# Row maxima shared by two or four heads, leaf solves spread over four column strips, and 512 mask matmuls left out

## The chip, the cores and the metric

The program runs on one core of one Trainium2 chip. The metric is the device time of one execution in microseconds. Before the change three runs took 2957.36, 2958.76 and 2963.85 us; the median is 2958.76 us.

## The reference, cut to what matters

Four layers work one after the other on an activation of 4 x 1024 rows by 256 columns: a linear attention, a gated feed-forward layer, a softmax attention with a triangular solve, and a mixture of experts. The change lies in the third. Its core is:

```python
logits = einsum('bhqd,bhkd->bhqk', q, k) * scale
probs = softmax(logits + causal_mask, axis=-1)
L = eye(s) - tril(probs, -1)
rhs = diagonal(probs)[..., None] * v
A = solve_triangular(L, rhs, lower=True)
```

There are 4 batches with 16 heads of 16 columns each, and 1024 rows per sequence. Row i of A is the weighted v of row i plus the sum of probs[i, j] times A[j] over all j < i. So a row block needs the solved rows of all blocks ahead of it.

## The kernel before, in words

The softmax attention is `softmax_and_solve`. It works on 16 row blocks p: 8 blocks of 128 rows for batches 0 and 1 (p = 0 to 7) and 8 for batches 2 and 3 (p = 8 to 15). A block handles 32 heads (`HEADS2`: 16 heads of two batches). Its row width is W = (p % 8 + 1) * 128 keys. For one block there are these tasks:

- `measure`, one per head: PE multiplies queries by keys into a PSUM room (`room(t)`, three rooms of 1024 columns, `ROOMS`), adds the causal bias with a matmul of `bias_b` (L1366), DVE takes the row maximum (`row_max`, L1175), ACT takes the exponential in place with its row sum (`sum_exp`, L1297).
- `log` and `turn_shift`: from maximum and sum comes one shift per row and head, which DMAs add as three more rows to the queries (`shift_rows`).
- `own` (four tasks of 8 heads): the transposed scores of the block with itself (L1380), again with a bias matmul (L1382), exponentiated by ACT into `own_T` (L1315).
- `past` and `next`, with `products` and `gather`: the transposed scores against earlier blocks (L1392), exponentiated (L1321, L1326), times the solved rows (L1405, L1417).
- `leaves`: DVE transposes (L1211) bring the four 32x32 triangles of each head to GpSimd, which inverts them in 31 steps of two operations (L1161, L1165). `inverse` is the DVE transpose back (L1217).
- `leaf` (q = 0 to 3) and `partial` (q = 0 to 2), the chain of the solve: `solve_leaf` multiplies the 32 rows of strip q of every head by the inverse (L1434, 32 matmuls of 32x32 by 16), DVE copies the result to `a_sb` (`keep_rows`, L1261), `partial` multiplies the solved rows by the next strip's probabilities (L1441, 32 matmuls), and DVE adds the result to the right side (`right_side`, L1256). Both write `ps_g` at the partitions of strip q.

In the trace each float32 matmul has two records, so a burst of 32 matmuls shows as x64.

The order is written out by `solve_plan`, one list that all engines follow, each taking its part in that order. `begin` lists the tasks ahead of block 0 and of block 8; `fill(p)` lists the work for the next blocks (`own` and `scored` of p + 1, `measured` of p + 2), and `chain(p)` the solve of block p. The chain's events are put between the units of `fill` by their number: the first leaf after unit 6, the others at even counts over the rest. `leaves` of block p + 1 follows unit 7. A room is free again when its exponential is done (`free`).

## Time and profile before

| what | us |
|---|---|
| median of three runs | 2958.76 |
| the profiled execution | 2961.01 |
| its span, first to last instruction | 2959.2 |
| the softmax attention with its solve, from 872 to 2311 us of the span | 1439 |
| TensorE (PE) busy over the span | 2449.7 |
| VectorE (DVE) busy | 1380.7 |
| ScalarE (ACT) busy | 1025.7 |
| GpSimd (POOL) busy | 855.7 |

The profile is of one execution. Busy times are sums over one engine, with overlapping records counted once. PE and PEld are the matmuls and the weight loads of TensorE. In rows of the timeline, brackets give the idle time of that engine ahead of the row and what ended it. PEclk is the granted TensorE clock as a share of 2.4 GHz.

### The profile page before, as it was taken

What the parts mean: (1) busy time and instruction counts of PE and PEld (TensorE: products, weight loads), DVE (VectorE), ACT (ScalarE), POOL (GpSimd) and SP (SyncE); (2) the same over time, 40 slices, a digit from 0 to 9 for tenths busy, and PEclk for the clock granted to TensorE, in tenths of its full rate; (3) what the DMA queues carried; (4) which work ended last, traced back from release to release, by engine and by line L of the source; (5) the groups of instructions that cost most, each with busy time, mean ns of one, the idle gap of its engine ahead of it and who ended that gap; (6) DMA issues with size and microseconds to landing.
All of it is one profiled execution on the core that took longest, in us unless ns stands there. A gap on an engine that the chain in (4) does not pass through costs nothing. (4 is left out here: it accounts for less than half of the span.)

```text
span 2959.2 us, 51219 instructions
## 1 busy us (share of the span) xinstructions
PE 2449.7 (83%) x20920; PEld 1678.9 (57%) x20920; DVE 1380.7 (47%) x2802; ACT 1025.7 (35%) x1954; POOL 855.7 (29%) x1440
## 2 busy tenths in 40 slices
PE   7988699956554788888887588888888789999996
PEld 4666456533322666566575466655657656666664
DVE  5777533335454445544523554455452524333442
ACT  2222111112134455545643344555553212112110
POOL 2444211124224444441340653334314300000000
PEclk9999899978765555666675556666757789999998
DMA  2000000021761101000053111010000220000001
GB/s 78 1 1 1 33 1 0 0 76 64 122 103 12 13 12 13 2 13 13 8 66 38 12 12 13 12 12 2 2 2 2 63 68 1 1 0 0 0 0 57
DMA packets 92504, 68.59 MB, mean 23 GB/s; under 512 B 56483, under 2 KB 83619, under 8 KB 92163
## 3 DMA queue, kind: packets, MB, share of 16 engines
q1 hardware_dynamic: 88736, 59.08, 10.3%
q10 hardware_dynamic: 3555, 6.49, 1.7%
q8 instruction: 156, 2.56, 0.4%
q14 instruction: 57, 0.47, 0.1%
HBM read 43.99 MB, written 20.97 MB: 22 GB/s over the span
## 5 line engine op out<-in xcount | busy, mean ns | idle before, releaser
L1297 ACT ACTIVATE att_ps_s<-att_ps_s,att_neg_max 128x256 f32<-128x256 f32 (+7 forms) x512 | 364.7, 712 | 355.6 <-DVE att_neg_max L1175 351.9
L1363 PE MATMUL att_ps_s<-k_all,att_q_blk 96*128 96x512 bf16 (+3 forms) x768 | 315.4, 493 | 122.4 <-ACT att_ps_s L1297 98.9
L1175 DVE TENSOR_REDUCE att_neg_max<-att_ps_s 128x1 f32<-128x256 f32 (+7 forms) x512 | 368.0, 754 | 83.3 <-PE att_ps_s L1366 78.3
L1161 POOL TENSOR_TENSOR att_outer<-att_leaf,att_inverse 128x31 f32<-128x31 f32 (+15 forms) x496 | 249.5, 503 | 318.5 <-DVE att_leaf L1211 280.8
L1434 PE MATMUL att_ps_g<-att_rhs,att_inverse_T 32*32 32x16 f32 x4096 | 243.9, 209 | 43.2 <-DVE att_inverse_T L1217 37.8
L1165 POOL TENSOR_TENSOR att_inverse<-att_inverse,att_outer 128x31 f32<-128x31 f32 (+15 forms) x496 | 266.3, 537 | 38.9
L1434 PEld LDWEIGHTS att_ps_g<-att_rhs,att_inverse_T 32*32 32x32 f32 x4096 | 237.2, 145 | 60.1 <-DVE att_inverse_T L1217 40.9
L1811 PE MATMUL moe_ps_y<-moe_w,moe_hT 128*128 128x256 f32 x1152 | 263.8, 382 | 3.1 <-DVE moe_hT L1698 3.1
L1811 PEld LDWEIGHTS moe_ps_y<-moe_w,moe_hT 128*128 128x128 f32 x1152 | 220.4, 192 | 65.2 <-issue 32.5
L1709 DVE SCALAR_TENSOR_TENSOR moe_acc<-moe_ps_y,moe_comb,moe_acc 128x256 f32<-128x256 f32 x256 | 106.2, 477 | 289.7 <-PE moe_ps_y L1811 289.7
L1795 PE MATMUL moe_ps_h<-moe_xT,moe_w 128*128 128x512 f32 x512 | 232.8, 598 | 0.0
L1321 ACT ACTIVATE att_probs<-att_ps_s 128x1024 f32<-128x1024 f32 x168 | 170.9, 1023 | 176.2 <-PE att_ps_p L1405 115.0
L1363 PEld LDWEIGHTS att_ps_s<-k_all,att_q_blk 96*128 96x128 bf16 x768 | 69.7, 116 | 264.0 <-ACT att_ps_s L1297 212.3
L1392 PE MATMUL att_ps_s<-att_q_blk,k_all 99*128 99x128 bf16 x1792 | 180.6, 268 | 17.7 <-DVE att_rhs L1248 11.4
L1753 ACT ACTIVATE moe_hT<-moe_ps_h 128x512 f32<-128x512 f32 x128 | 69.5, 595 | 353.9 <-PE moe_ps_h L1795 288.5
L1405 PE MATMUL att_ps_p<-att_probs,a_sb 128*16 128x128 f32 x2688 | 145.1, 351 | 48.3 <-DVE att_u_T L1225 33.0
L1392 PEld LDWEIGHTS att_ps_s<-att_q_blk,k_all 99*128 99x128 bf16 x1792 | 141.4, 121 | 61.6 <-issue 32.0
L1153 POOL MEMSET att_inverse<- 128x1024 f32 x16 | 15.2, 951 | 517.5 <-DVE att_inverse_T L1217 507.7
L1441 PEld LDWEIGHTS att_ps_g<-a_sb,x_sb 32*32 32x32 f32 (+2 forms) x3072 | 153.1, 144 | 18.1 <-issue 15.0
L1261 DVE COPY a_sb<-att_ps_g 32x512 f32<-32x512 f32 x64 | 44.0, 687 | 252.6 <-PE att_ps_g L1434 252.6
L1441 PE MATMUL att_ps_g<-a_sb,x_sb 32*32 32x16 f32 (+2 forms) x3072 | 158.2, 205 | 2.4 <-DVE a_sb L1261 2.3
L1366 PE MATMUL att_ps_s<-att_bias_b,att_eye_b 128*128 128x128 bf16 x512 | 154.9, 305 | 0.0
(216 smaller groups left out, 3783.4 us busy)
## 6 DMA issues: line engine op xcount, KB each, us to landing
qk_parts<-rot_stage SPq DMA_DIRECT2D x8, 1536.0 KB, 5.9
att_q_blk<-qk_parts SPq DMA_DIRECT2D x192, 64.0 KB, 4.3
k_all<-qk_parts ACTq DMA_DIRECT2D x24, 256.0 KB, 23.6
k_all<-qk_parts SPq DMA_DIRECT2D x24, 256.0 KB, 9.4
x_rest<-x_sb SPq DMA_DIRECT2D x1, 4096.0 KB, 18.3
x_sb<-x_rest SPq DMA_DIRECT2D x8, 512.0 KB, 4.3
moe_w<-in_L_ffn_w SPq DMA_DIRECT2D x16, 256.0 KB, 5.4
out_x<-x_sb SPq DMA_DIRECT2D x4, 1024.0 KB, 8.4
```

The costliest lines, as they stand in the source:

```text
L1161: pool.tensor_tensor(t, leaf[:, k + 1:LEAF, k].unsqueeze(2).broadcast_to([P, below, w]), inverse[:, k, 0:w].unsqueeze(1).broadcast_to([P, ...
L1165: pool.tensor_tensor(inverse[:, k + 1:LEAF, 0:w], inverse[:, k + 1:LEAF, 0:w], t, ALU.add).then_inc(m["leaf_step"], 1)
L1175: dve.tensor_reduce(neg_max[:, t.p % 2, t.a:t.a + 1], room(t)[:, 0:W], AX, ALU.max, negate=True).then_inc(m["maxed"], 1)
L1297: act.activation(room(t)[:, 0:W], room(t)[:, 0:W], ACT.Exp, bias=neg_max[:, t.p % 2, t.a:t.a + 1], accum_out=total[:, t.p % 2, t.a:t.a + 1 ...
L1321: act.activation(probs[:, PAST[t] % 2], room(t), ACT.Exp).then_inc(m["expd"], 1)
L1363: mm = pe.matmul(room(t)[:, c:c + w], q_blk[0:KROWS, p % 3, n, :], k_all[0:KROWS, n, c:c + w], start=True, stop=not own)
L1366: mm = pe.matmul(room(t)[:, W - P:W], eye_b[:], bias_b[:], start=False, stop=True)
L1392: mm = pe.matmul(room(t)[:, at:at + P], k_all[:, h0 + x, (j0 + y) * P:(j0 + y + 1) * P], q_blk[:, t.p % 3, h0 + x, :], start=True, stop=True)
L1434: mm = pe.matmul(ps_g[r, h, :], inverse_T[r, :, h], rhs[r, h, :], start=True, stop=True)
L1441: mm = pe.matmul(ps_g[r2, h, :], own_T[p % 2][0:(q + 1) * LEAF, h, r2], a_of(p, p % NB, h)[0:(q + 1) * LEAF], start=True, stop=True)
L1795: mm = pe.matmul(ps_h[:, e % 2, k2, :], w, xT[:, b, k, :], start=(k == 0), stop=(k == KC - 1))
L1811: mm = pe.matmul(ps_y[:, i, :], hT[:, e % 2, k, i * P:(i + 1) * P], w_2[:, e, k, :], start=(k == 0), stop=(k == KC - 1))
```

## The change

For row blocks with p % 8 = 0 and 1 four heads share a room, with 2 and 3 two heads; from 4 on it stays at one head. The matmuls stay one per head (and bias), DVE takes one maximum over all heads of the room, and ACT takes one exponential per head. `ps_g` is split in two halves: `leaf_of(c)` for the leaf results and `side_of(c)` for the right sides. Head h now writes to partitions 32c to 32c + 31 with c = h % 4, where before it wrote to the partitions of strip q. The right side is put into PSUM by four matmuls with the identity (`eye`) ahead of a leaf, and `partial` accumulates onto it; DVE then copies, and no longer adds. Copies of both kinds become four instructions, one per column strip. The bias matmul of `own` is gone: what it masked is not read by the leaves, nor by `partial`.

```diff
--- before.py
+++ after.py
@@ -926,13 +926,19 @@
 SLOTS = 2
 
 
+def heads_at_once(p):
+
+    return (4, 4, 2, 2, 1, 1, 1, 1)[p % TPB]
+
+
 def solve_plan():
 
 
 
 
     def measured(p):
-        return [Task("measure", p, h) for h in range(HEADS2)]
+        n = heads_at_once(p)
+        return [Task("measure", p, h) for h in range(0, HEADS2, n)]
 
     def own(p):
         return [Task("own", p, g) for g in range(4)]
@@ -964,8 +970,8 @@
 
         units = measured(p) + [Task("log", p)]
         ahead = measured(p + 1)
-        units += ahead[:3] + [Task("turn_shift", p)] + ahead[3:12] + own(p) + ahead[12:15] + [Task("leaves", p)]
-        return units + ahead[15:] + [Task("log", p + 1), Task("turn_shift", p + 1)]
+        units += ahead[:1] + [Task("turn_shift", p)] + ahead[1:4] + own(p) + ahead[4:5] + [Task("leaves", p)]
+        return units + ahead[5:] + [Task("log", p + 1), Task("turn_shift", p + 1)]
 
     def fill(p):
         i = p % TPB
@@ -1050,7 +1056,7 @@
         u_T = sb("u_T", [P, 8, P])
         rhs = sb("rhs", [P, HEADS2, HD])
         ps_s = ps("ps_s", [P, ROOMS, SEQ])
-        ps_g = ps("ps_g", [P, HEADS2, HD])
+        ps_g = ps("ps_g", [P, 4, 8, HD])
         ps_p = ps("ps_p", [P, SLOTS, P])
         names = ("const_ready", "scored", "maxed", "expd", "multiplied", "past_taken", "gathered", "u_added",
                  "u_turned", "logged", "shifted", "shift_turned", "split_step", "parts_ready", "shift_in",
@@ -1062,6 +1068,14 @@
         KQ = KROWS + 3
         STEPS = 2 * (LEAF - 1)
         plan = solve_plan()
+
+        def leaf_of(c):
+
+            return ps_g[c * LEAF:(c + 1) * LEAF, 0]
+
+        def side_of(c):
+
+            return ps_g[c * LEAF:(c + 1) * LEAF, 1]
 
         def completed(t):
 
@@ -1170,9 +1184,10 @@
             @blk.vector
             def _(dve):
                 def row_max(t):
-                    W = (t.p % NB + 1) * P
+                    W, n = (t.p % NB + 1) * P, heads_at_once(t.p)
                     dve.wait_ge(m["scored"], SCORED[t])
-                    dve.tensor_reduce(neg_max[:, t.p % 2, t.a:t.a + 1], room(t)[:, 0:W], AX, ALU.max,
+                    dve.tensor_reduce(neg_max[:, t.p % 2, t.a:t.a + n],
+                                      room(t).rearrange("p (n w) -> p n w", n=n)[:, :, 0:W], AX, ALU.max,
                                       negate=True).then_inc(m["maxed"], 1)
 
                 def make_shift(p):
@@ -1253,13 +1268,17 @@
                 def right_side(p, q):
                     r = rows_of(q)
                     dve.wait_ge(m["partial_done"], p * 3 + q)
-                    dve.tensor_tensor(rhs[r], ps_g[r], rhs[r], ALU.add).then_inc(m["rhs_ready"], 1)
+                    for c in range(4):
+                        last = dve.tensor_copy(rhs[r].rearrange("p (g c) d -> p c g d", c=4)[:, c], side_of(c))
+                    last.then_inc(m["rhs_ready"], 1)
 
                 def keep_rows(p, q):
                     r = rows_of(q)
                     dve.wait_ge(m["rows_done"], p * 4 + q + 1)
-                    dve.tensor_copy(a_half(p)[r], ps_g[r].rearrange("p h d -> p (h d)")
-                                    ).then_inc(m["rows_copied"], 1)
+                    for c in range(4):
+                        last = dve.tensor_copy(a_half(p)[r].rearrange("p (g c d) -> p c g d", c=4, d=HD)[:, c],
+                                               leaf_of(c))
+                    last.then_inc(m["rows_copied"], 1)
 
                 dve.tensor_copy(eye_b[:], eye).then_inc(m["const_ready"], 1)
                 dve.tensor_copy(bias_b[:], const["causal_bias"]).then_inc(m["const_ready"], 1)
@@ -1292,10 +1311,13 @@
                 measured = 0
 
                 def sum_exp(t, n):
-                    W = (t.p % NB + 1) * P
+                    W, step = (t.p % NB + 1) * P, SEQ // heads_at_once(t.p)
                     act.wait_ge(m["maxed"], n)
-                    act.activation(room(t)[:, 0:W], room(t)[:, 0:W], ACT.Exp, bias=neg_max[:, t.p % 2, t.a:t.a + 1],
-                                   accum_out=total[:, t.p % 2, t.a:t.a + 1]).then_inc(m["expd"], 1)
+                    for k in range(heads_at_once(t.p)):
+                        out, h = room(t)[:, k * step:k * step + W], t.a + k
+                        last = act.activation(out, out, ACT.Exp, bias=neg_max[:, t.p % 2, h:h + 1],
+                                              accum_out=total[:, t.p % 2, h:h + 1])
+                    last.then_inc(m["expd"], 1)
 
                 def logarithm(p):
                     act.wait_ge(m["expd"], LAST["measure", p])
@@ -1350,20 +1372,22 @@
                         pe.wait_ge(m[name], value)
 
                 def measure(t):
-                    p, n = t.p, t.a
-                    W = (p % NB + 1) * P
-                    if n == 0:
+                    p = t.p
+                    W, step = (p % NB + 1) * P, SEQ // heads_at_once(p)
+                    if t.a == 0:
                         pe.wait_ge(q_loaded[p % 3], (p // 3 + 1) * 16 * NSLOT * 2)
-                    if p % NB == 0 and n % 8 == 0:
-                        pe.wait_ge(k_loaded[n // 8], (p // NB + 1) * 16 * NSLOT)
+                    if p % NB == 0 and t.a % 8 == 0:
+                        pe.wait_ge(k_loaded[t.a // 8], (p // NB + 1) * 16 * NSLOT)
                     free(t)
-                    for c in range(0, W, 512):
-                        w = min(512, W - c)
-                        own = c + w == W
-                        mm = pe.matmul(room(t)[:, c:c + w], q_blk[0:KROWS, p % 3, n, :],
-                                       k_all[0:KROWS, n, c:c + w], start=True, stop=not own)
-                        if own:
-                            mm = pe.matmul(room(t)[:, W - P:W], eye_b[:], bias_b[:], start=False, stop=True)
+                    for k in range(heads_at_once(p)):
+                        out, h = room(t)[:, k * step:k * step + W], t.a + k
+                        for c in range(0, W, 512):
+                            w = min(512, W - c)
+                            own = c + w == W
+                            mm = pe.matmul(out[:, c:c + w], q_blk[0:KROWS, p % 3, h, :],
+                                           k_all[0:KROWS, h, c:c + w], start=True, stop=not own)
+                            if own:
+                                mm = pe.matmul(out[:, W - P:W], eye_b[:], bias_b[:], start=False, stop=True)
                     mm.then_inc(m["scored"], 1)
 
                 def turn_shift(t):
@@ -1377,9 +1401,8 @@
                     pe.wait_ge(m["shift_in"], 48 * (p + 1))
                     for h in range(8):
                         out = room(t)[:, h * P:(h + 1) * P]
-                        pe.matmul(out, k_all[:, 8 * t.a + h, i * P:(i + 1) * P], q_blk[:, p % 3, 8 * t.a + h, :],
-                                  start=True, stop=False)
-                        mm = pe.matmul(out, bias_b[:], eye_b[:], start=False, stop=True)
+                        mm = pe.matmul(out, k_all[:, 8 * t.a + h, i * P:(i + 1) * P], q_blk[:, p % 3, 8 * t.a + h, :],
+                                       start=True, stop=True)
                     mm.then_inc(m["scored"], 1)
 
                 def scores(t):
@@ -1430,16 +1453,23 @@
                     pe.wait_ge(m["inverse_taken"], p + 1)
                     pe.wait_ge(m["rhs_ready"], p * 4 + q + 1)
                     at_least(pe, m["rows_copied"], p * 4 + q)
+                    if q < 3:
+                        r2 = rows_of(q + 1)
+                        for c in range(4):
+                            pe.matmul(side_of(c), eye[:, r2], rhs[:].rearrange("p (g c) d -> p c g d", c=4)[:, c],
+                                      start=True, stop=False, skip_group_check=True)
                     for h in range(HEADS2):
-                        mm = pe.matmul(ps_g[r, h, :], inverse_T[r, :, h], rhs[r, h, :], start=True, stop=True)
+                        mm = pe.matmul(leaf_of(h % 4)[:, h // 4], inverse_T[r, :, h], rhs[r, h, :], start=(q == 3),
+                                       stop=True, skip_group_check=True)
                     mm.then_inc(m["rows_done"], 1)
 
                 def partial(p, q):
                     r2 = rows_of(q + 1)
                     pe.wait_ge(m["rows_copied"], p * 4 + q + 1)
                     for h in range(HEADS2):
-                        mm = pe.matmul(ps_g[r2, h, :], own_T[p % 2][0:(q + 1) * LEAF, h, r2],
-                                       a_of(p, p % NB, h)[0:(q + 1) * LEAF], start=True, stop=True)
+                        mm = pe.matmul(side_of(h % 4)[:, h // 4], own_T[p % 2][0:(q + 1) * LEAF, h, r2],
+                                       a_of(p, p % NB, h)[0:(q + 1) * LEAF], start=False, stop=True,
+                                       skip_group_check=True)
                     mm.then_inc(m["partial_done"], 1)
 
                 pe.wait_ge(m["const_ready"], 4)
```

On PE, the end of the fill of block 0 read as follows before. L1441 and L1434 are `partial` and `leaf`, L1392 are `next` scores, L1372 turns the shift, L1380 and L1382 are the first matmuls of `own` and its bias.

```order
L1441 MATMUL att_ps_g<-a_sb,x_sb 32x16 x32
L1392 MATMUL att_ps_s<-att_q_blk,k_all 128x128 x16
L1372 MATMUL att_ps_s<-const,att_shift 32x128
L1392 MATMUL att_ps_s<-att_q_blk,k_all 128x128 x16
L1434 MATMUL att_ps_g<-att_rhs,att_inverse_T 32x16 x32
L1380 MATMUL att_ps_s<-att_q_blk,k_all 128x128
L1382 MATMUL att_ps_s<-att_eye_b,att_bias_b 128x128
```

The same place on PE now, with the leaf before it; L1459 are the identity matmuls, L1462 the leaf, L1470 `partial`, L1387 and L1390 `measure` and its bias, L1415 `next`, L1404 `own`.

```order
L1459 MATMUL att_ps_g<-att_rhs,const 32x128 x4
L1462 MATMUL att_ps_g<-att_rhs,att_inverse_T 32x16 x32
L1387 MATMUL att_ps_s<-k_all,att_q_blk 128x384
L1390 MATMUL att_ps_s<-att_bias_b,att_eye_b 128x128
L1387 MATMUL att_ps_s<-k_all,att_q_blk 128x384
L1390 MATMUL att_ps_s<-att_bias_b,att_eye_b 128x128
L1415 MATMUL att_ps_s<-att_q_blk,k_all 128x128 x8
L1470 MATMUL att_ps_g<-a_sb,x_sb 32x16 x32
L1415 MATMUL att_ps_s<-att_q_blk,k_all 128x128 x8
L1396 MATMUL att_ps_s<-const,att_shift 32x128
L1415 MATMUL att_ps_s<-att_q_blk,k_all 128x128 x16
L1462 MATMUL att_ps_g<-att_rhs,att_inverse_T 32x16 x32
```

The leaf and `partial` keep their 32 matmuls, every leaf but a block's last gets four identity matmuls ahead of it, the last `partial` stands one `next` unit later, and `own` is one run without bias matmuls.

On DVE, the beginning of the fill of block 0 before. L1175 is the row maximum, L1217 the inverse's transpose, L1261 and L1256 the copy and the addition of the chain, L1211 the leaves of block 1.

```order
L1175 TENSOR_REDUCE att_neg_max<-att_ps_s 128x1 x2
L1217 STREAM_TRANSPOSE att_inverse_T<-att_inverse 128x1024
L1261 COPY a_sb<-att_ps_g 32x512
L1175 TENSOR_REDUCE att_neg_max<-att_ps_s 128x1 x2
L1211 STREAM_TRANSPOSE att_leaf<-x_sb 32x1024 x4
L1175 TENSOR_REDUCE att_neg_max<-att_ps_s 128x1 x4
L1256 TENSOR_TENSOR att_rhs<-att_ps_g,att_rhs 32x512
L1175 TENSOR_REDUCE att_neg_max<-att_ps_s 128x1 x6
L1261 COPY a_sb<-att_ps_g 32x512
```

The same place on DVE now; L1189 is the row maximum, L1232, L1226 the transposes, L1279 and L1272 the copies of the chain.

```order
L1189 TENSOR_REDUCE att_neg_max<-att_ps_s 128x2 x2
L1232 STREAM_TRANSPOSE att_inverse_T<-att_inverse 128x1024
L1279 COPY a_sb<-att_ps_g 32x8x16 x4
L1189 TENSOR_REDUCE att_neg_max<-att_ps_s 128x2 x2
L1226 STREAM_TRANSPOSE att_leaf<-x_sb 32x1024 x4
L1189 TENSOR_REDUCE att_neg_max<-att_ps_s 128x2
L1272 COPY att_rhs<-att_ps_g 32x8x16 x4
L1189 TENSOR_REDUCE att_neg_max<-att_ps_s 128x2 x3
L1279 COPY a_sb<-att_ps_g 32x8x16 x4
```

The events keep their places by unit number, but a unit of `measure` is now two heads. Each copy of the chain is four instructions.

## Rows read from the trace of the kernel before

**Rows 1.** The page: busy share of each engine, and granted TensorE clock in 40 slices.
```profile
PE 2449.7 (83%) x20920; PEld 1678.9 (57%) x20920; DVE 1380.7 (47%) x2802; ACT 1025.7 (35%) x1954; POOL 855.7 (29%) x1440
PEclk9999899978765555666675556666757789999998
```

**Rows 2.** Busy time by stretch: opening, blocks 0, 5, 7, 15, then the whole attention.
```profile
872.00:950.50 78.50, 37.81 (x259) 19.41 (x257) 36.76 (x86) 43.51 (x148) 33.05 (x62) 0.59 0.36 28
950.50:1019.40 68.90, 55.50 (x693) 43.14 (x693) 33.20 (x53) 30.34 (x74) 33.21 (x64) 0.55 0.14 13
1278.90:1384.80 105.90, 91.54 (x1097) 62.14 (x1097) 52.98 (x63) 59.74 (x93) 33.27 (x64) 0.63 0.07 9
1576.10:1670.50 94.40, 62.32 (x698) 47.33 (x698) 39.72 (x87) 41.57 (x136) 33.80 (x64) 0.54 0.09 10
2279.50:2311.00 31.50, 25.91 (x448) 25.25 (x448) 4.82 (x7) 0.00 (x0) 0.00 (x0) 0.50 0.01 2
...
872.00:2311.00 1439.00, 1184.04 (x14973) 847.92 (x14971) 674.03 (x970) 727.39 (x1376) 532.33 (x1022) 0.62 0.13 14
```

**Rows 3.** Groups by line: count | busy us, mean ns of one | idle before.
```profile
L1434 PE MATMUL att_ps_g<-att_rhs,att_inverse_T 32*32 32x16 f32 x4096 | 243.9, 209 | 43.2 <-DVE att_inverse_T L1217 37.8 <-issue 5.4
L1441 PE MATMUL att_ps_g<-a_sb,x_sb 32*32 32x16 f32 (+2 forms) x3072 | 158.2, 205 | 2.4 <-DVE a_sb L1261 2.3
L1382 PE MATMUL att_ps_s<-att_eye_b,att_bias_b 128*128 128x128 bf16 x512 | 94.8, 278 | 0.0
L1261 DVE COPY a_sb<-att_ps_g 32x512 f32<-32x512 f32 x64 | 44.0, 687 | 252.6 <-PE att_ps_g L1434 252.6
L1225 DVE COPY att_u_T<-att_ps_p 128x128 f32<-128x128 f32 x96 | 25.7, 288 | 134.3 <-PE att_ps_p L1405 133.7
```

**Rows 4.** Timeline of PE bursts: start, length, instruction; leaves (one cut after 0.3 us), partials, others.
```profile
1262.44 3.81 PE L1434 MATMUL att_ps_g<-att_rhs,att_inverse_T 32*32 32x16 f32 x64
...
1062.19 3.81 PE L1434 MATMUL att_ps_g<-att_rhs,att_inverse_T 32*32 32x16 f32 x64
...
1062.19 0.52 PE L1434 MATMUL att_ps_g<-att_rhs,att_inverse_T 32*32 32x16 f32 x6
...
2284.07 3.59 PE L1441 MATMUL att_ps_g<-a_sb,x_sb 32*32 32x16 f32 x64 [0.77 <-DVE a_sb L1261]
...
1115.59 2.19 PE L1441 MATMUL att_ps_g<-a_sb,x_sb 32*32 32x16 f32 x64
...
1012.91 2.05 PE L1417 MATMUL att_ps_s<-att_p_next,a_sb 128*16 128x128 f32 x64
...
186.98 1.08 PE L470 MATMUL lin_ps_o<-lin_scores,lin_v_pad 128*32 128x128 f32 x32
```

**Rows 5.** Clock of three of those bursts (last columns: granted clock, DMA share, GB/s).
```profile
1262.40:1266.30 3.90, 3.90 (x70) 3.83 (x67) 0.02 (x1) 0.27 (x1) 0.00 (x0) 0.93 0.47 103
1062.20:1066.00 3.80, 3.80 (x66) 3.76 (x66) 0.79 (x2) 1.60 (x6) 3.32 (x7) 0.50 0.00 0
1115.60:1117.80 2.20, 2.20 (x69) 2.17 (x66) 0.32 (x2) 0.99 (x4) 1.90 (x4) 1.00 0.00 0
```

**Rows 6.** Timeline of ACT: exponentials of `own`, then of `measure` at 512 columns.
```profile
899.38 1.02 ACT L1315 ACTIVATE x_sb<-att_ps_s 128x1024 f32<-128x1024 f32 x1 [0.68 <-PE att_ps_s L1382]
...
1052.82 0.66 ACT L1297 ACTIVATE att_ps_s<-att_ps_s,att_neg_max 128x512 f32<-128x512 f32 x1 [0.20 <-DVE att_neg_max L1175]
1053.49 0.65 ACT L1297 ACTIVATE att_ps_s<-att_ps_s,att_neg_max 128x512 f32<-128x512 f32 x1
...
1055.13 0.66 ACT L1297 ACTIVATE att_ps_s<-att_ps_s,att_neg_max 128x512 f32<-128x512 f32 x1 [0.19 <-DVE att_neg_max L1175]
...
1059.37 0.66 ACT L1297 ACTIVATE att_ps_s<-att_ps_s,att_neg_max 128x512 f32<-128x512 f32 x1 [3.47 <-DVE att_neg_max L1175]
```

**Rows 7.** Timeline of DVE and PE around the leaves and the inverse of block 0.
```profile
903.64 7.59 DVE L1211 STREAM_TRANSPOSE att_leaf<-x_sb 32x1024 f32<-32x1024 f32 x4
...
949.25 1.25 DVE L1217 STREAM_TRANSPOSE att_inverse_T<-att_inverse 128x1024 f32<-128x1024 f32 x1 [14.50 <-POOL att_inverse L1165]
...
955.93 7.62 DVE L1211 STREAM_TRANSPOSE att_leaf<-x_sb 32x1024 f32<-32x1024 f32 x4
```

## The prediction

> **What bounds the kernel now.** I read the page first: PE is busy for 83% of the span, every other engine for less than half, and the granted TensorE clock is low in the middle [rows 1]. Then the busy time by stretch. The softmax attention lasts 1439 us; PE is busy in 1184 of them, ACT in 727, DVE in 674, at a granted clock of 0.62 [rows 2]. A typical block (5) takes 105.9 us with PE busy in 91.5. So PE sets the time of most blocks, and what leaves PE leaves the time. Three stretches are different. The opening (872 to 950.5) has PE busy for only 37.8 of 78.5 us, blocks 0 and 7 (and their counterparts) have gaps of 13 and 32 us, and the last block (2279.5 to 2311) is a bare chain with nothing beside it [rows 2]. Then the groups by line: leaf and partial matmuls keep PE busy for 243.9 and 158.2 us, which is 402 of the 1184, for multiplications by only 16 columns [rows 3].
>
> **How long a record of such a burst takes.** A leaf burst is 64 records in 3.81 us, so 57 ns for each after the last one's 0.2 us of latency. It takes this at a granted clock of 0.93 and of 0.50 alike [rows 4, 5]. A partial burst takes 3.59 us, and 2.19 us where the clock is 1.00, which is 53 and 31 ns for a record [rows 4, 5]. All 32 heads of such a burst use one and the same 32x32 tile of the array. Where four column strips take turns, the trace has 64 records of `gather`, with eight times the columns, in 2.05 us, and 32 of the linear attention in 1.08 us: (2.05 - 0.2) / 64 = 29 ns and (1.08 - 0.2) / 32 = 28 ns [rows 4]. The changed leaf and partial take turns in that same way (c = h % 4).
>
> I take the nearest rows, 28 ns: a burst is then 64 x 0.028 + 0.2 = 1.99 us. The bounds lie far apart. Downward, a strip's 57 ns shared by four tiles would be 14 ns and a burst 1.1 us. Upward, nothing changes: 3.81 and 3.3 us (158.2 / 48). The leaf may keep its 57 ns alone: it does not follow the clock as the partial does, so something else than the array holds it, perhaps the weights, which it reads 32 elements apart.
>
> The Trainium skill (SBUF — State Buffer, Door 1, on cachelines) says that accesses which go to a new 16-byte line each time pay a penalty, so for float32 a stride of over four elements is not free. By that rule the leaf's 57 ns is a cost of its strided weights; it fits the row, and it would stay if four strips share the read. The Trainium skill (TensorE: Matmul & The Clock Gate, The mechanism) also says that a weight load overlaps matmuls in flight only where the row group differs. The new bursts keep one row group and change the column strip alone, so by this rule they would not get shorter and the time would be that of rival three below. The column-strip rows of this trace speak against it: the linear attention's records load 32 columns of weights as a leaf's do and stream eight times as many values, and yet follow each other after 28 ns, not 57.
>
> **The change part by part.** The sum is made against the profiled execution, 2961.0 us, which is 2.2 above the median.
> - Leaf: 64 bursts from 243.9 us to 64 x 1.99 = 127: minus 117.
> - Partial: 48 bursts from 158.2 us to 48 x 1.99 = 95.5: minus 63.
> - Identity matmuls: four ahead of 48 leaves, 8 records of 128 columns in four strips. Their 128 columns are those of `gather`; at the low clock I double its 28 ns: 8 x 0.056 = 0.45 us, plus 22. Bounds: 8 x 0.028 = 0.22 us, and 8 x 0.2 us with nothing side by side = 1.6 us, so plus 11 to plus 77.
> - The bias of `own`: 512 matmuls of 128 columns. In [rows 6] ACT idles 0.68 us ahead of each `own` exponential, so a room of 16 matmuls comes every 1.70 us, 106 ns for each matmul at the low clock; about a third of them run at the high one at half of that, so 0.088 x 512 = 45 us of PE. With half the matmuls a room needs 0.85 us, and ACT's 1.02 us is late next, so I count minus 40. Bounds: minus 45, and minus 27 if every room then waits for ACT and half are at the high clock (64 rooms x 0.42).
> - Rooms of several heads: at 512 columns ACT could do a head every 0.67 us (1053.49 - 1052.82), but three heads take 1055.13 - 1052.82 = 2.31 us, so 0.77 each, because only three rooms circulate [rows 6]. With two heads to a room it is late by its own rate: 0.10 us for each of 32 heads in six blocks, and 0.07 in two: minus 24 us of room waits. More important is what a burst of the chain costs here: ACT sits idle for 3.47 us over a partial [rows 6]. Six heads in three rooms are 4 us of ACT work, more than a burst of 1.99. That would be up to 8 us in each of four or so blocks beyond the burst itself, but the first maximum now comes one head later. Bounds: minus 60, and plus 8 if the later start of each refill (0.5 us, 5 events in 3 blocks) is all that shows. I take minus 30.
> - Copies: DVE has four short ones in place of one of 687 ns, 112 times. A 128x128 copy takes 288 ns alone [rows 3], and three more behind it at about 0.2 us make 0.9 us, so plus 0.2 x 112 = 24 us of DVE, half idle in these stretches. It is on the path in the last block (7 x 0.2 = 1.4 us) and where DVE is near its limit (1024 columns): plus 5. Bounds: minus 10 if a quarter of the columns is really a quarter of the time, and plus 52 if all four cost 0.288 and all show.
> - What is late next: GpSimd. From the end of the leaves (911.2) to the inverse's transpose (949.25) there are 38 us, whatever PE does, and the leaves of the next block follow the transpose by 5 us and last 7.6 [rows 7]. So a block can't take less than about 38 + 1.3 + 5 + 7.6 = 52 us. Block 0 takes 68.9 now and comes near; in the opening only what lies ahead of the leaves counts, and block 7 waits for the leaves of block 8. I give back 10 (bounds 0 and 40).
>
> Sum: -117 - 63 + 22 - 40 - 30 + 5 + 10 = -213, so 2961 - 213 = 2748 for a profiled execution and 2746 on the footing of the median. I say **2746**. The last block alone, on its bare chain, should go from 31.5 us to 31.5 - 4 x 1.82 + 3 x 0.45 - 3 x 1.6 + 1.4, about 22 us.
>
> **The rivals.**
> - The four strips are worth more: 14 ns for a record, bursts of 1.1 us. For it: rows of gather are held by their 128 columns, eight times as many. Against it: no burst of these rows goes below 28 ns for a record. Leaf -173, partial -105, give-back 30 in place of 10: 2961 - 173 - 105 + 22 - 40 - 30 + 5 + 30 = 2670.
> - The leaf keeps 57 ns, partial gets 28. For it: the leaf's time is the same at both clocks. Against: nothing shows a read shared by the strips. 2961 - 63 + 22 - 40 - 30 + 5 + 5 = 2860.
> - No strip helps: weights are loaded one after the other. Against it: 28 and 29 ns where four strips take turns [rows 4]. Then 2961 + 22 - 40 - 30 + 10 = 2923.
> - Slower than before: a change of strip costs, as the change of shape does now. The first record of a leaf is followed after 78 ns and not 57 (the first six take 0.52 us, which is 78 + 4 x 57 and the last one's 0.2 [rows 4]). Every second record changes strip: 32 x 0.021 = 0.67 us in each of 112 bursts, 75 us, and no record gets shorter. With the identity matmuls at 22, copies at 22 and 70 of gains: 2961 + 75 + 22 + 22 - 70 = 3010. It decides from (70 - 44) / 112 = 0.23 us for a burst on.
>
> **How the numbers follow.** Forecast 0.45 (own range 2700 to 2800), more from the strips 0.22, leaf unchanged 0.18, no strip helps 0.09, slower 0.06. [...] About 900 us of PE work stays here at 0.62 [rows 2]; a granted clock 0.02 higher or lower is some 30 us of it, which is inside the range. The range of 2650 to 2890 takes in the first three cases with their bounds and leaves 0.17 out. What a measurement can tell from no change is 0.2%, 6 us. So: faster 0.91, the same 0.03 (the edge of the fourth case), slower 0.06.
>
> **What would show it.** Leaf matmuls x64 in about 2.0 us and partials likewise; if leaves read 3.8 and partials 2.0 it is the third case. `own` exponentials 1.0 to 1.1 us apart. Exponentials at 512 columns 0.67 us apart for longer than three heads, and little ACT idle time over a burst in blocks 0 and 1. Identity matmuls 0.45 us for four. DVE copies of a strip 0.9 us for four. Blocks 0 and 8 at 52 us or more, with DVE waiting for GpSimd's inverse. The last block near 22 us. I am wrong if PE stays as busy as it is, or if PE is freed but the blocks keep their length because ACT or DVE waits take its place.

## The result, and the profile after

Against 2958.06 us for the kernel before (2957.14 to 2963.85, four runs), the changed kernel takes **2719.73 us** (2713.95 to 2721.11, four runs). The ratio is 0.9187, 95% interval 0.9169 to 0.9205, so 238 us are gone. The forecast was 2746; the range held. The profiled execution took 2721.1 us, 239.9 less than the one of before.

The page after, share of each engine and granted clock, answers to [rows 1]:

```profile
PE 2134.6 (78%) x20792; PEld 1389.7 (51%) x20792; DVE 1413.2 (52%) x2978; ACT 1017.1 (37%) x1954; POOL 861.3 (32%) x1440
PEclk9999989997877555666776556666777799999998
```

PE loses 315 us of busy time and the span 240. So some 75 us of what PE gave up have become waits. DVE gains 32 us. The busy time by stretch answers to [rows 2]: opening, block 0, block 5, block 6, block 7, block 15, the whole attention. The columns are span; busy us of PE, PEld, DVE, ACT, POOL; granted clock, DMA share, GB/s.

```profile
872.00:951.60 79.60, 28.47 (x210) 21.42 (x210) 30.38 (x38) 42.04 (x152) 33.67 (x63) 0.52 0.42 30
951.60:1003.10 51.50, 36.45 (x686) 25.73 (x683) 34.65 (x58) 29.07 (x70) 33.59 (x65) 0.56 0.12 18
1217.30:1304.10 86.80, 71.09 (x1097) 41.66 (x1093) 56.19 (x84) 59.68 (x93) 33.39 (x65) 0.67 0.08 11
1393.30:1486.70 93.40, 56.79 (x1192) 41.94 (x1188) 25.13 (x51) 35.35 (x75) 33.70 (x65) 0.72 0.70 78
1486.70:1561.90 75.20, 33.33 (x631) 26.04 (x627) 34.61 (x60) 33.88 (x104) 34.14 (x65) 0.50 0.14 12
2052.50:2072.60 20.10, 10.32 (x468) 8.89 (x464) 8.04 (x28) 0.00 (x0) 0.00 (x0) 0.50 0.01 3
872.00:2072.60 1200.60, 871.20 (x14848) 560.58 (x14848) 706.41 (x1146) 718.83 (x1376) 537.37 (x1022) 0.64 0.15 17
```

The attention goes from 1439 to 1201 us and holds the whole gain. From first leaf to first leaf the blocks now take, before in brackets:

| block | 0 | 1 | 2 | 3 | 4 | 5 | 6 | 7 |
|---|---|---|---|---|---|---|---|---|
| first half | 51.5 (68.9) | 61.3 (76.7) | 72.8 (88.2) | 80.1 (94.7) | 86.8 (105.9) | 89.2 (106.2) | **93.4 (85.1)** | 75.2 (94.4) |
| second half | 51.6 (66.8) | 59.1 (77.6) | 72.2 (89.5) | 80.0 (93.2) | 86.9 (107.6) | 89.2 (106.1) | 51.5 (68.2) | 20.1 (31.5) |

The blocks with a successor give 13 to 21 us each, the last one 11.4, except block 6: it became 8.3 us slower. Part of that is work moved there. The first leaf of block 7 stands behind six units of `measure` for block 8, and such a unit is now four heads: 24 heads are measured in block 6 in place of 6 (ACT has x75 instructions there, in the kernel before x39), and fewer in block 7. Blocks 6 and 7 together went from 179.5 to 168.6 us. The stretch from 872 us to the first leaf gained nothing.

The length of a block comes from one profiled execution and repeats only to a few us. Block 11 takes 80.0 us here and 83.7 us in a kernel further down whose edit doesn't touch it (the earlier transposes of the leaves).

The groups by line, answering to [rows 3] (L1462 leaf, L1470 partial, L1459 identity matmuls, L1404 `own`, L1279 and L1272 the copies, L1232 the inverse's transpose):

```profile
L1462 PE MATMUL att_ps_g<-att_rhs,att_inverse_T 32*32 32x16 f32 x4096 | 97.9, 235 | 1.4 <-issue 1.4
L1279 DVE COPY a_sb<-att_ps_g 32x128 f32<-32x128 f32 x256 | 73.4, 287 | 131.1 <-PE att_ps_g L1462 128.4
L1272 DVE COPY att_rhs<-att_ps_g 32x128 f32<-32x128 f32 x192 | 55.2, 288 | 30.4 <-PE att_ps_g L1470 27.4
L1404 PE MATMUL att_ps_s<-att_q_blk,k_all 99*128 99x128 bf16 x512 | 48.8, 265 | 15.4 <-DMA att_q_blk<-att_shift_parts 10.2 <-ACT att_ps_s L1318 5.2
L1470 PE MATMUL att_ps_g<-a_sb,x_sb 32*32 32x16 f32 (+2 forms) x3072 | 46.8, 205 | 3.9 <-DVE a_sb L1279 3.9
L1459 PE MATMUL att_ps_g<-att_rhs,const 128*32 128x128 f32 x384 | 26.9, 364 | 55.0 <-DVE att_inverse_T L1232 52.3 <-issue 2.7
L1232 DVE STREAM_TRANSPOSE att_inverse_T<-att_inverse 128x1024 f32<-128x1024 f32 x16 | 19.8, 1237 | 37.1 <-POOL att_inverse L1179 37.1
```

Leaf, partial and identity together take 171.6 us of PE where leaf and partial took 402.1: minus 230. The prediction had minus 158. The bursts answer to [rows 4]; PE's timeline, first a partial at a high clock, then the last block, where nothing stands beside the chain:

```profile
1154.09 0.73 PE L1470 MATMUL att_ps_g<-a_sb,x_sb 32*32 32x16 f32 x64
...
2051.92 0.66 PE L1459 MATMUL att_ps_g<-att_rhs,const 128*32 128x128 f32 x8 [2.10 <-DVE att_inverse_T L1232]
2052.50 1.50 PE L1462 MATMUL att_ps_g<-att_rhs,att_inverse_T 32*32 32x16 f32 x64
2055.29 1.05 PE L1470 MATMUL att_ps_g<-a_sb,x_sb 32*32 32x16 f32 x64 [1.29 <-DVE a_sb L1279]
2057.70 0.66 PE L1459 MATMUL att_ps_g<-att_rhs,const 128*32 128x128 f32 x8 [1.35 <-issue]
```

With four strips a partial takes 1.05 us at a granted clock of 0.50 and down to 0.73 where the clock is high. So (1.05 - 0.2) / 64 = 13 ns and 8 ns for a record, where the forecast had 28. A leaf takes 1.50 us, (1.5 - 0.2) / 64 = 20 ns, at either clock. The last columns of these two windows, the middle of a leaf burst each, have the clock:

```profile
1393.30:1394.70 1.40, 1.40 (x68) 1.40 (x64) 0.00 (x0) 0.15 (x1) 0.74 (x2) 1.00 0.00 0
2052.50:2054.00 1.50, 1.50 (x68) 1.39 (x64) 0.00 (x0) 0.00 (x0) 0.00 (x0) 0.50 0.00 0
```

Two theories were open then for the size of each part. Theory A: what leaves PE leaves the time, so each part is worth its busy time. Theory B says that the freed PE time is worth less wherever another engine or a transfer is late next, so that the parts bring less in time than in busy us. Each part was undone alone.

### The profile page after: what moved, and what is told of

Read it like the earlier page. It is cut to its first block and busy times, and to the rows that moved or that the text cites. A ratio compares the mean times of both kernels' runs of the same rounds, so it can differ in the third digit from the quotient of the medians.

```text
span 2719.3 us, 51138 instructions
## 1 busy us (share of the span) xinstructions
PE 2134.6 (78%) x20792; PEld 1389.7 (51%) x20792; DVE 1413.2 (52%) x2978; ACT 1017.1 (37%) x1954; POOL 861.3 (32%) x1440
## 5 line engine op out<-in xcount | busy, mean ns | idle before, releaser
L1387 PE MATMUL att_ps_s<-k_all,att_q_blk 96*128 96x512 bf16 (+3 forms) x768 | 302.3, 493 | 109.2 <-ACT att_ps_s L1318 86.2
L1189 DVE TENSOR_REDUCE att_neg_max<-att_ps_s 128x1 f32<-128x640 f32 (+7 forms) x352 | 346.1, 1026 | 60.0 <-PE att_ps_s L1390 57.5
L1175 POOL TENSOR_TENSOR att_outer<-att_leaf,att_inverse 128x31 f32<-128x31 f32 (+15 forms) x496 | 252.5, 509 | 280.0 <-DVE att_leaf L1226 242.3
L1739 DVE SCALAR_TENSOR_TENSOR moe_acc<-moe_ps_y,moe_comb,moe_acc 128x256 f32<-128x256 f32 x256 | 106.2, 477 | 288.4 <-PE moe_ps_y L1841 288.4
L1343 ACT ACTIVATE att_probs<-att_ps_s 128x1024 f32<-128x1024 f32 x168 | 170.9, 1026 | 147.0 <-PE att_ps_p L1428 86.8
L1415 PE MATMUL att_ps_s<-att_q_blk,k_all 99*128 99x128 bf16 x1792 | 176.5, 263 | 36.8 <-issue 11.9
L1387 PEld LDWEIGHTS att_ps_s<-k_all,att_q_blk 96*128 96x128 bf16 x768 | 74.8, 123 | 214.1 <-ACT att_ps_s L1318 155.0
L1428 PE MATMUL att_ps_p<-att_probs,a_sb 128*16 128x128 f32 x2688 | 136.9, 335 | 58.6 <-DVE att_u_T L1240 40.3
L1415 PEld LDWEIGHTS att_ps_s<-att_q_blk,k_all 99*128 99x128 bf16 x1792 | 138.1, 119 | 79.5 <-issue 41.5
L1390 PE MATMUL att_ps_s<-att_bias_b,att_eye_b 128*128 128x128 bf16 x512 | 150.0, 304 | 0.0
L1825 PEld LDWEIGHTS moe_ps_h<-moe_xT,moe_w 128*128 128x128 f32 x512 | 97.1, 192 | 96.2 <-issue 93.7
L531 POOL TENSOR_TENSOR moe_ln_out_rstd<-moe_ln_out_var,const 128x4 f32<-128x4 f32 x8 | 8.1, 1009 | 424.1 <-DVE moe_ln_out_var L525 424.1
L1279 DVE COPY a_sb<-att_ps_g 32x128 f32<-32x128 f32 x256 | 73.4, 287 | 131.1 <-PE att_ps_g L1462 128.4
L1226 DVE STREAM_TRANSPOSE att_leaf<-x_sb 32x1024 f32<-32x1024 f32 x64 | 122.7, 1917 | 0.7
L1428 PEld LDWEIGHTS att_ps_p<-att_probs,a_sb 128*16 128x16 f32 x2688 | 70.0, 110 | 91.5 <-issue 62.5
## 6 DMA issues: line engine op xcount, KB each, us to landing
k_all<-qk_parts SPq DMA_DIRECT2D x24, 256.0 KB, 11.4
```

What stands on the lines that cost most here:

```text
L1175: pool.tensor_tensor(t, leaf[:, k + 1:LEAF, k].unsqueeze(2).broadcast_to([P, below, w]), inverse[:, k, 0:w].unsqueeze(1).broadcast_to([P, ...
L1189: dve.tensor_reduce(neg_max[:, t.p % 2, t.a:t.a + n], room(t).rearrange("p (n w) -> p n w", n=n)[:, :, 0:W], AX, ALU.max, negate=True).the ...
L1226: last = dve.transpose(leaf[r].rearrange("p i j -> p (i j)"), own_T[p % 2][r, :, r].rearrange("p h i -> p i h"))
L1343: act.activation(probs[:, PAST[t] % 2], room(t), ACT.Exp).then_inc(m["expd"], 1)
L1387: mm = pe.matmul(out[:, c:c + w], q_blk[0:KROWS, p % 3, h, :], k_all[0:KROWS, h, c:c + w], start=True, stop=not own)
L1390: mm = pe.matmul(out[:, W - P:W], eye_b[:], bias_b[:], start=False, stop=True)
```

## Experiments: one part undone

All edits are against the changed kernel. The time given for an edit is the difference of the two ratios to the kernel before, times 2960 us. The intervals of two ratios together leave 7 to 9 us to either side of it.

**The strips.** `ps_g` is one tile again, with one copy and one addition per event and no identity matmuls:

```diff
-                        mm = pe.matmul(leaf_of(h % 4)[:, h // 4], inverse_T[r, :, h], rhs[r, h, :], start=(q == 3),
+                        mm = pe.matmul(ps_g[r, h, :], inverse_T[r, :, h], rhs[r, h, :], start=True, stop=True)
...
-                    for c in range(4):
-                        last = dve.tensor_copy(rhs[r].rearrange("p (g c) d -> p c g d", c=4)[:, c], side_of(c))
+                    dve.tensor_tensor(rhs[r], ps_g[r], rhs[r], ALU.add).then_inc(m["rhs_ready"], 1)
```

> The changed kernel with leaf and partial put back to one 32x32 tile each, one copy and one addition per strip, no identity matmuls. PE busy time rises by 402.1 - 171.6 = 230 us; DVE is relieved by 112 x 0.46 = 52 us. Theory A: the time rises by 200 to 230 us, to about 2920 to 2950. Theory B: by 130 to 180 us, since the blocks that lie at 51.5 us behind GpSimd's inverse had a part of their gain cut off and since DVE's four copies took some of it back.

Measured: 2910.88 us, ratio 0.9826 (0.9809 to 0.9843). The strips are worth 189 us, between the two theories. The groups of that kernel show the old bursts again:

```profile
L1445 PE MATMUL att_ps_g<-att_rhs,att_inverse_T 32*32 32x16 f32 x4096 | 244.0, 210 | 57.3 <-DVE att_inverse_T L1224 51.4 <-issue 5.9
L1452 PE MATMUL att_ps_g<-a_sb,x_sb 32*32 32x16 f32 (+2 forms) x3072 | 156.0, 204 | 2.5 <-DVE a_sb L1268 2.3 <-issue 0.2
```

PE is busy for 2398.5 us in it, 264 more than in the changed kernel, for 189 us of time. So 75 us of freed PE time don't reach the end.

**The bias of `own`.** The 512 bias matmuls are back:

```diff
-                        mm = pe.matmul(out, k_all[...], q_blk[...], start=True, stop=True)
+                        pe.matmul(out, k_all[...], q_blk[...], start=True, stop=False)
+                        mm = pe.matmul(out, bias_b[:], eye_b[:], start=False, stop=True)
```

> The changed kernel with the 512 bias matmuls of own put back, nothing else. Theory A (the terms of the sum stand each for itself, since PE sets the time of most blocks): PE gets back about 46 us of busy time (the own matmuls took 48.8 us in the changed kernel, 94.8 plus the same again side by side before) and the time rises by 35 to 46 us, to about 2755 to 2765. Theory B (PE was relieved beyond what ACT, DVE and GpSimd let through, so that undoing one part costs less than its PE time): plus 10 to 30 us, with own exponentials 1.7 us apart again but the blocks of 51.5 us unchanged.

Measured: 2738.46 us, ratio 0.9233 (0.9208 to 0.9258): 14 us. That is below my lower bound of 27. ACT's wait ahead of the exponentials of `own`, first with the bias, then in the changed kernel:

```profile
L1337 ACT ACTIVATE x_sb<-att_ps_s 128x1024 f32<-128x1024 f32 x64 | 64.3, 1031 | 86.0 <-PE att_ps_s L1406 85.9
```

```profile
L1337 ACT ACTIVATE x_sb<-att_ps_s 128x1024 f32<-128x1024 f32 x64 | 62.8, 1032 | 53.6 <-PE att_ps_s L1404 53.0
```

The rooms did become shorter: ACT waits 32 us less. But PE itself gave up less than was forecast. With the bias PE is busy for 2158.4 us in place of 2134.6, so 24 us more and not 45. The rows of `own` alone take 36 us more (84.8 in place of 48.8), and the other rows of PE take 12 us less at a granted clock of the attention of 0.65 in place of 0.64. So most of the missing time was missing in PE's busy time already.

Blocks 0 and 8 take 51.8 and 51.5 us with the bias and 51.5 and 51.6 without. In the first four exponentials of the opening ACT has no gap in either kernel, since measure exponentials still stood before it. Blocks 2 and 10 do gain (77.1 to 72.8 and 77.2 to 72.2), 5 and 13 by 3.2 each. Block 6 goes the other way: 86.0 with the bias, 93.4 without, though no bias matmul of `own` lies in it (x1192 PE instructions in both). The profiled executions differ by 20.6 us, and by 28 without block 6. The gaps described further down are 23.6 us there with the bias and 28.3 without, so 4.7 of the 7.4 us are gaps.

**Rooms of several heads.** `heads_at_once` returns 1 everywhere, with the opening order of before:

```diff
-    return (4, 4, 2, 2, 1, 1, 1, 1)[p % TPB]
+    return 1
```

> The changed kernel with one head to a room in all blocks and the tasks of the opening at their former places. Theory A: the rooms were worth what the prediction said, 30 us or so: 2740 to 2755. Theory B: where bursts of the chain are short, three rooms of one head already cover them, and the rooms are worth 0 to 12 us, most of it in blocks 1 and 9 (61.2 and 59.2 us in the changed kernel).

Measured: 2739.51 us, ratio 0.9251 (0.9234 to 0.9268): 19 us. `fill(p)` measures the heads of block p + 2, so the rooms of two heads (row blocks 2, 3, 10 and 11) are used in blocks 0, 1, 8 and 9. These take 54.9, 62.4, 56.1 and 63.4 us with one head to a room, against 51.5, 61.3, 51.6 and 59.1: together 13.3 us. Block 7, which measures with four heads to a room, takes 85.2 against 75.2, but block 6 takes 88.1 against 93.4, since the larger units moved heads from block 7 into block 6; the two together gain 4.7 us. Blocks 2 and 10 (72.1 and 72.6 against 72.8 and 72.2) measure one head to a room in either kernel and say nothing of the rooms.

Exponentials at 512 columns, first in the kernel with one head, then in the changed one:

```profile
1045.31 0.66 ACT L1318 ACTIVATE att_ps_s<-att_ps_s,att_neg_max 128x512 f32<-128x512 f32 x1 [2.52 <-DVE att_neg_max L1189]
...
1047.62 0.66 ACT L1318 ACTIVATE att_ps_s<-att_ps_s,att_neg_max 128x512 f32<-128x512 f32 x1 [0.19 <-DVE att_neg_max L1189]
```

```profile
1029.21 0.66 ACT L1318 ACTIVATE att_ps_s<-att_ps_s,att_neg_max 128x512 f32<-128x512 f32 x1 [1.86 <-DVE att_neg_max L1189]
...
1033.26 0.66 ACT L1318 ACTIVATE att_ps_s<-att_ps_s,att_neg_max 128x512 f32<-128x512 f32 x1
...
1035.74 0.66 ACT L1318 ACTIVATE att_ps_s<-att_ps_s,att_neg_max 128x512 f32<-128x512 f32 x1 [1.03 <-DVE att_neg_max L1189]
```

One head to a room: three heads in 2.31 us, 0.77 each. Two heads to a room: six heads in 4.05 us, 0.68 each, and ACT's idle time behind a burst is 1.03 and 1.86 us where [rows 6] had 3.47. Both mechanisms of the prediction are seen; how the 13.3 us divide between them no run shows.

The three parts make 189 + 14 + 19 = 222 of 238 us. They are measured one at a time and needn't add up exactly.

## Experiments: what holds the new bursts and blocks

**The leaf's weights.** The inverse is stored with each head's 32 values side by side, and the DVE transpose writes them there with a stride:

```diff
-                        mm = pe.matmul(leaf_of(h % 4)[:, h // 4], inverse_T[r, :, h], rhs[r, h, :], start=(q == 3),
+                        mm = pe.matmul(leaf_of(h % 4)[:, h // 4], inverse_T[r, h, :], rhs[r, h, :], start=(q == 3),
```

> The changed kernel with the inverses laid out so that a head's 32 weights in a partition lie side by side (the DVE transpose writes with a stride in their place). In the changed kernel a leaf record takes 21 ns and a partial one 13.5, with the same number of weights. Theory A (strided weights hold the leaf): leaf bursts fall from 1.53 to about 1.05 us, at the high clock to 0.75, 64 x 0.5 = 32 us of PE, and the time by 10 to 25 us. Theory B (something else holds the leaf, such as the accumulation or the identity matmuls ahead): bursts stay at 1.5 us and the time stays or rises by up to 10 us if the transpose takes 1.9 us in place of 1.24.

Measured: 2699.91 us, ratio 0.9105 (0.9084 to 0.9127), 24 us faster than the changed kernel. Two leaf bursts in its timeline, at the low and at the high clock:

```profile
953.44 1.05 PE L1462 MATMUL att_ps_g<-att_rhs,att_inverse_T 32*32 32x16 f32 x64
...
1387.22 0.73 PE L1462 MATMUL att_ps_g<-att_rhs,att_inverse_T 32*32 32x16 f32 x64
```

And two of its groups:

```profile
L1462 PE MATMUL att_ps_g<-att_rhs,att_inverse_T 32*32 32x16 f32 x4096 | 60.5, 200 | 1.7 <-issue 1.7
L1232 DVE STREAM_TRANSPOSE att_inverse_T<-att_inverse 128x1024 f32<-128x1024 f32 x16 | 30.7, 1916 | 39.7 <-POOL att_inverse L1179 39.7
```

Now the leaf is as short as a partial and follows the clock. So its strided weights held it at one length at either clock. That is shown on four strips; on one tile the row of 57 ns looks the same, but no run changes the layout alone there. The price is the transpose, whose writes lie 32 elements apart: 1916 ns in place of 1237, in front of the first leaf. So blocks 0 and 8, which wait for it, take 51.9 us each and not less. The Trainium skill (SBUF — State Buffer, Door 1, on cachelines) has a penalty for accesses that go to a new 16-byte line each time. By it both sides should pay, the strided reads of PE and the strided writes of DVE, and both are seen to.

**GpSimd's floor.** The transposes that bring the leaves of blocks 1, 9 and 15 are put right behind the inverse event of blocks 0, 8 and 14:

```diff
                 plan.append(events[k])
+                if events[k].kind == "inverse" and p in (0, 8, 14):
+                    plan.append(Task("leaves", p + 1))
```

> The changed kernel with the transposes that bring the leaves of blocks 1, 9 and 15 to GpSimd placed right behind the inverse's transpose of blocks 0, 8 and 14, before the first copies of the chain. Theory A: blocks 0, 8 and 14 (51.5, 51.6 and 51.5 us) are held by GpSimd, whose 31 steps start only when these transposes are done, about 5 us after the inverse. Then each goes to 47 to 49 us and the time falls by 6 to 12, to 2708 to 2714. Theory B: GpSimd is close to PE there but not alone; the earlier transposes (7.6 us of DVE) delay the row maxima and the copies, blocks stay at 51 to 53 and the time within 3 us of 2720.

Measured: 2710.47 us, ratio 0.9157 (0.9139 to 0.9174): 9 us faster, which is little more than its interval; the blocks show it more clearly. Blocks 0, 8 and 14 take 47.7, 48.1 and 51.3 us. Block 0 of that kernel:

```profile
948.80:996.50 47.70, 34.65 (x686) 24.46 (x682) 34.05 (x58) 28.77 (x70) 33.64 (x65) 0.60 0.10 19
```

GpSimd's chain, whose start follows those transposes, set the length of blocks 0 and 8. Block 14 is at the same length without being held by that start: the earlier transposes give 0.2 us.

**DVE's copies.** Three more copies per event go to a spare buffer:

```diff
+                    for c in range(3):
+                        dve.tensor_copy(spare[r, c], side_of(c))
```

> The changed kernel with three more copies of a strip ahead of the four of each event of the chain, written to a spare buffer that nobody reads: 112 x 3 x 0.288 = 97 us more of DVE work, 0.87 us in each event. Theory A (my prediction's term: a fifth of such time shows, in the last block and where DVE is near its limit): the time rises by 15 to 30 us, to 2735 to 2750. Theory B (each event is a chain from burst to burst and PE has nothing else ready in time, so all of it shows): plus 80 to 97, to 2800 to 2817. Theory C (DVE has room everywhere but in the last block, 7 x 0.87 = 6 us): 2723 to 2730.

Measured: 2777.35 us, ratio 0.9379 (0.9357 to 0.9401): plus 57 us for 97 us of copies. No theory had it right; about 0.6 of such time shows. Most of it is in blocks 2, 5, 10 and 13 (6 to 8 us each) and the last (the chain ends 26 us after its first leaf, not 20), little in blocks 3 and 11 (2.2 and 1.0 us), and block 6 got 4.3 us shorter. The two rows of the copies above have 128.6 us where one copy and one addition had 44.0 + 33.1. If the same share shows, an estimate, these 51.5 us cost about 30.

## Experiments: why block 6 became slower

In block 6 the keys of batches 2 and 3 are loaded: 24 DMAs of 256 KB, DMA share 0.70. PE of the changed kernel has four gaps there that no semaphore of the program ends:

```profile
1424.15 1.01 PE L1415 MATMUL att_ps_s<-att_q_blk,k_all 99*128 99x128 bf16 x8 [6.29 <-issue]
1436.16 0.50 PE L1415 MATMUL att_ps_s<-att_q_blk,k_all 99*128 99x128 bf16 x3 [5.58 <-issue]
1462.28 0.62 PE L1428 MATMUL att_ps_p<-att_probs,a_sb 128*16 128x128 f32 x6 [8.04 <-issue]
1477.04 2.76 PE L1440 MATMUL att_ps_s<-att_p_next,a_sb 128*16 128x128 f32 x48 [8.35 <-issue]
```

The timeline of the kernel before had three:

```profile
1535.43 1.04 PE L1405 MATMUL att_ps_p<-att_probs,a_sb 128*16 128x128 f32 x13 [5.03 <-issue]
1559.12 1.88 PE L1434 MATMUL att_ps_g<-att_rhs,att_inverse_T 32*32 32x16 f32 x31 [2.93 <-issue]
1572.51 0.69 PE L1425 MATMUL att_ps_s<-const,att_u_T 128*128 128x128 f32 x2 [4.33 <-issue]
```

And its block 6 by stretch, for its busy times and clock:

```profile
1491.00:1576.10 85.10, 67.56 (x1125) 52.42 (x1125) 19.52 (x30) 29.25 (x39) 33.31 (x65) 0.72 0.71 85
```

The gap at 1436.16 stands in the middle of a room, behind five of eight matmuls that wait for nothing. 28.3 us of such gaps now, 12.3 before. Theory: the load keeps PE from getting its instructions. Rivals: the gaps belong to that place of the program; or only the bytes matter, whatever their form.

**Almost no keys.** Only 64 of 1024 columns per head are loaded (part of the loading is left out). My expectation speaks of 12 DMAs; there are 24, in either kernel.

```diff
-                            load_keys(sp, k_all, src, 1, c, k_loaded[c])
+                            for n in range(NSLOT):
+                                sp.dma_start(k_all[n * HD:(n + 1) * HD, 8 * c:8 * c + 8, 0:64], ...)
```

> The changed kernel, but of the keys of batches 2 and 3 only 64 of 1024 columns for each head are loaded (part of the loading is left out), in the same 12 DMA instructions. Theory A: in block 6 the matmuls lack instructions while these loads run (28.3 us of gaps on PE above 1.5 us that nothing in the program explains, against 12.3 in the kernel before). Then block 6 goes from 93.4 us to about 86.8 + (the difference of a wider block with fewer heads ahead) - in numbers 68 to 75, the gaps to under 5 us, and the whole to 2695 to 2705. Theory B: the gaps come from somewhere else (the instructions of PE at that place of the program): block 6 stays at 93, the time at 2715 to 2725.

Measured: 2686.4 us, ratio 0.9081 (0.9063 to 0.9098). Block 6:

```profile
1392.30:1447.90 55.60, 47.54 (x1188) 36.48 (x1184) 24.89 (x51) 34.75 (x75) 33.65 (x65) 0.87 0.21 24
```

It falls from 93.4 to 55.6, further than I expected, and no such gap is left. The whole became 31 us faster. The 37.8 us are 28.3 of gaps and 9.3 of longer PE work (56.8 busy against 47.5): in the kernel with the gaps the granted clock of the stretch is 0.72, here 0.87.

**The same in the kernel before:**

> The kernel before, with only 64 of 1024 key columns for each head of batches 2 and 3 loaded (part of the loading is left out). It asks how much the load costs there, against 93.4 to 55.6 us of block 6 in the changed kernel with and without it (38 us). Theory A: the load costs a fixed amount of instruction supply, whatever PE does beside it: before gives up the same, block 6 goes from 85.1 to about 50 and the time falls by 30 to 38 us, to 2921 to 2929. Theory B: slow bursts on one tile need few instructions for each us, so the load was partly hidden behind them: before gives up only 5 to 15 us (block 6 at 70 to 80), to 2944 to 2954, and 20 to 30 us of the change's gain are lost again in this place.

Measured: 2943.86 us, ratio 0.9944 (0.9928 to 0.9959): 17 us, and block 6 from 85.1 to 69.9.

```profile
1495.20:1565.10 69.90, 64.27 (x1124) 51.04 (x1124) 19.27 (x30) 29.19 (x39) 33.38 (x64) 0.79 0.19 20
```

Here the load cost 15.2 us (12.3 of gaps, 3.3 of busy time). In the changed kernel it costs 37.8. So some 22 us of the change's gain went back in this block: without the load block 6 would have gone from 69.9 to 55.6, like the others. The whole times say less, 31 - 17 = 15 us with about 9 to either side.

**The load paced**, each DMA behind the landing of the one before in its group:

```diff
+                                if n:
+                                    sp.wait_ge(k_loaded[c], 16 * (NSLOT + n))
```

> The changed kernel with the loads of the second half's keys paced: within each group of heads, the next DMA is issued only when the one before it has landed. Theory A (the loads' share of the DMA engines starves the instruction supply of PE): DMA share in block 6 falls from 0.70, the loads last longer, gaps above 1.5 us fall from 28.3 to under 15, and the time by 10 to 20 us, to 2700 to 2710. Theory B (any load of this kind, or its bytes, costs the same): the gaps move but their sum stays at 25 to 30, time 2715 to 2725. Theory C: the loads become late for block 8: its period grows and the time rises to over 2725.

Measured: 2744.75 us, ratio 0.9271 (0.9254 to 0.9288): 25 us slower, as the third theory had it, though the time is lost in blocks 6 and 7 (100.3 and 91.7 us) and not in block 8. The gaps by issue are gone, at rows of 2 KB and a DMA share of 0.30 in block 6, but PE waits for the keys:

```profile
1463.74 0.29 PE L1392 MATMUL att_ps_s<-k_all,att_q_blk 96*128 96x128 bf16 x1 [17.69 <-DMA k_all<-qk_parts]
...
1514.54 0.29 PE L1392 MATMUL att_ps_s<-k_all,att_q_blk 96*128 96x128 bf16 x1 [16.64 <-DMA k_all<-qk_parts]
```

**The load in three pieces**, columns 0 to 383 in its old place, the others one and two blocks later:

```diff
-                            load_keys(sp, k_all, src, 1, c, k_loaded[c])
+                            keys(c, 0, 3 * P, k_loaded[c])
...
+                        for c in range(4):
+                            keys(c, 3 * P, 5 * P, more[0])
+                    if p == NB:
+                        for c in range(4):
+                            keys(c, 5 * P, NB * P, more[1])
```

> The changed kernel with the keys of batches 2 and 3 loaded in three pieces: columns 0 to 383 where all were loaded before, 384 to 639 behind the shift rows of block 9, 640 to 1023 one block later. All is loaded, 72 DMAs in place of 24. Theory A (PE is held as long as key bytes are on their way, in proportion to them): block 6 gets 5/8 of the 38 us back and goes from 93.4 to about 70, but blocks 8 to 10 get the same 24 us between them, time 2715 to 2725. Theory B (what is lost depends on what PE does beside the load: blocks 8 and 9 wait for GpSimd and have room): block 6 at about 70, blocks 8 to 10 together not more than 8 us longer, time 2700 to 2710.

Measured: 2682.4 us, ratio 0.9061 (0.9046 to 0.9076): 37 us faster than the changed kernel, more than either theory gave. Block 6 takes 56.8 us and blocks 7 and 8 stay at 75.3 and 51.4, though the other bytes now run there:

```profile
1389.90:1446.70 56.80, 45.97 (x1188) 35.37 (x1184) 24.86 (x51) 34.87 (x75) 33.53 (x65) 0.94 0.39 58
```

**The same pieces, all at the old place:**

```diff
-                            load_keys(sp, k_all, src, 1, c, k_loaded[c])
+                            for a, b in ((0, 3 * P), (3 * P, 5 * P), (5 * P, NB * P)):
+                                for n in range(NSLOT):
+                                    sp.dma_start(k_all[n * HD:(n + 1) * HD, 8 * c:8 * c + 8, a:b], ...)
```

> The changed kernel with the keys of batches 2 and 3 cut into the same three column pieces (0 to 383, 384 to 639, 640 to 1023), but all of them at the place where all were loaded before: the same bytes at the same time, 72 DMAs in place of 24, rows of 768, 512 and 768 bytes in place of 2 KB. It asks why the pieces spread over three blocks took away all of the 38 us and not 5/8 of it. Theory A (the bytes that are on their way at one time): block 6 stays at 85 to 95 us, time 2712 to 2725. Theory B (the long rows, behind which an instruction load has to wait): block 6 goes to 56 to 65 us and the time to 2680 to 2695.

Measured: 2689.28 us, ratio 0.9077 (0.9062 to 0.9092).

```profile
1390.30:1452.20 61.90, 51.03 (x1188) 38.26 (x1185) 24.89 (x51) 34.91 (x74) 33.55 (x65) 0.80 0.77 102
```

The DMA engines are as busy as before (0.77) and move more per us, yet block 6 takes 61.9 us and the gaps above 1.5 us sum to 2.7. So it is not the bytes alone, nor busy DMA engines alone: the form counts, rows of 2 KB in the slow case, 768 and 512 bytes here. Three things changed together, though, the rows, the size of a DMA and their number, and no run takes them apart. Nor do rows of 2 KB make gaps by themselves: the paced load has them, at less than half the share, and has none.

What the gaps wait for, the queues of the window 1429.5 to 1436.2 of the changed kernel suggest (queue, kind: packets, MB, share of 16 engines):

```profile
q1 hardware_dynamic: 244, 0.43, 55.0%
q8 instruction: 1, 0.02, 1.5%
```

In that gap key packets run and one packet of instructions. The trace has the time of every such packet, of 16 KB each. Each of the four gaps holds one: it starts 2.9, 2.7, 4.6 and 4.6 us after PE has stopped, and PE goes on 1.7, 1.3, 1.7 and 1.7 us after it has landed. From the gap at 1424.15 on I also counted PE's records (matmuls, weight loads and those of its sequencer) up to each next gap: 256, 768 and 256. The three gaps of the kernel before lie 768 and 256 apart. So PE stops where a block of 256 instructions ends. With almost no keys the next packet starts 0.2 to 1.4 us after PE has passed such a place; ahead of the four gaps it started 8.2, 9.2, 10.5 and 11.0 us after. The instructions came late because their transfer began late. That is as far as the trace goes.

The Trainium skill (Runtime: NRT & Kernel Launch, Instruction fetch mechanics) says that instructions arrive in 16 KiB blocks of 256 through a DMA queue of their own, and that this is mostly hidden. The packets and the count fit the first; here the second does not hold, at 28.3 us. The Trainium skill (DMA: Bandwidth & Descriptors, Queues, rings and completion order) says that a DMA engine changes queue only behind a whole packet of descriptors. By that rule an instruction block would wait longer behind long rows at each turn, but no run here shows such a turn, so that last link is argued.

Why the kernel before lost less is argued from sizes: its partial burst, 64 records with their loads, took 3.59 us [rows 4] and now 1.05. Four strips use up instructions three times as fast, so less of a late block is covered by the instructions at hand. The kernel with the strips undone supports this: with the same load its block 6 has three such gaps, of 4.75, 3.44 and 5.93 us, 14.1 in place of 28.3. Its block 6 is still 91.2 us long, since PE is busy in 71.1 of them.

**Three edits together** (side-by-side inverse, earlier leaves, keys in three pieces):

> The changed kernel with three of these edits together: the inverse laid out so that the leaf's weights lie side by side, the earlier transposes of the leaves in blocks 0, 8 and 14, and the keys in three pieces. If the single gains add (24 from the layout, 9 from the transposes, 0 to 18 from the keys), 2669 to 2687. If two of them fill the same waits (the layout left blocks 0, 8 and 14 at 51.9, 51.9 and 49.5, so it gained elsewhere), still 2680 to 2695; above 2700 would mean that they work against each other.

Measured, five runs: **2659.17 us** (2652.75 to 2661.78), ratio 0.8982 (0.8967 to 0.8997), the fastest kernel of this study. The single gains were 24, 9 and 37, which sum to 70; the three edits together brought 61. With their intervals this is no clear difference, and my expectation, which had at most 18 for the keys, was too low.

## Why the prediction came out as it did

- **PE bounds most blocks.** Held: the blocks got shorter with PE's busy time. But PE's 315 us were worth 240, and the 75 are in the places below.
- **28 ns for a record.** This step failed. The term of the sum was mis-sized: 13 ns (8 at the high clock) for partials, 20 for leaves. Leaf: -146 in place of -117; partial: -111 in place of -63. The nearest rows, `gather` and the linear attention, stream eight times as many columns, so 28 ns was their own time and no limit of taking turns. The rival with 14 ns had the partial right; it had the leaf too short, and its 2670 was not reached, because the leaf keeps its strided weights, the copies cost more, and block 6 lost. The side-by-side layout shows the leaf's part.
- **Weight loads of one row group.** The rule that I set against the column-strip rows (the Trainium skill, TensorE: Matmul & The Clock Gate, The mechanism) speaks of no overlap there; 13 ns for a 32-column load and its matmul, where one tile needs 53, disagree, so the trace decides against it for column strips.
- **Identity matmuls, +22.** They take 26.9 us, 0.58 us to the start of the leaf.
- **Bias of `own`, -40.** Failed, with 14 us below the bound of 27. The first step that failed is the size: 45 us of PE were forecast, and in the changed kernel the bias costs 24. The second is that every block would pay it out: blocks 0 and 8 are held by GpSimd, and block 6 with the bias is 7.4 us shorter than without, of which the gaps explain 4.7.
- **Rooms, -30.** 19 us. Both parts are seen: a head in a room of two takes ACT 0.68 us in place of 0.77, and ACT idles for 1 to 2 us behind a burst where it idled for 3.47. The blocks with two heads to a room gain 13.3 us, blocks 6 and 7 together 4.7.
- **Copies, +5.** Failed. Four copies take 1.18 us, 0.28 each with nothing saved behind the first: the upper bound of 52 us of DVE was met. With the share that showed for three more copies, an estimate, about 30 us of it show, not 5.
- **GpSimd late next, 52 us.** Held in blocks 0 and 8: 51.5 and 51.6, and an earlier start takes them to 47.7 and 48.1. Block 14's 51.5 is something else. The opening gave nothing, and the last block took 20.1 us where 22 were forecast.
- **What no step had:** block 6. Freed PE time there turned into a wait for instructions, 22 us by the blocks of single executions.

So too small a gain for the strips was partly offset by too large a gain for the bias, too cheap copies and the missing block 6. In time the strips brought 189 us where the terms for leaf, partial, identity matmuls and copies make 153; the bias 14 for 40, the rooms 19 for 30. The total was 26 us off, its terms in busy time by up to 48. That errors of opposite sign met so nearly is luck.

## What to carry to other kernels

Small float32 matmuls with few columns should take turns over the four column strips, with their weights side by side in memory; pay attention to what the copies out of four strips cost, since each is an instruction with a fixed price. When a burst gets three times denser in instructions, look at what large transfers run beside it: gaps on PE that nothing ends, some multiple of 256 instructions apart, are a reason to cut those transfers into pieces with shorter rows, or to spread them. The price of a part in busy time is its price in the end only where no other engine is late next, so find these blocks first.

## What the runs showed of the hardware

- Four column strips: 13 ns per float32 record of 32x32 by 16 at the low clock and 8 at the high one, against 53 and 31 on one tile.
- With its weights 32 elements apart such a record took 57 ns on one tile and 20 on four strips, at either clock; side by side, on four strips, 13 and 8 ns. A DVE transpose whose writes lie 32 elements apart took 1916 ns in place of 1237.
- A DVE copy from PSUM of 32 partitions by 128 takes 287 ns; one of 128 by 128 takes 288 [rows 3].
- 24 loads of 256 KB with rows of 2 KB, at a DMA share of 0.70, went with 28.3 us of gaps on PE, at multiples of 256 instructions; each gap ended 1.3 to 1.7 us behind the landing of a 16 KB packet of instructions that had started late. The same bytes in 72 loads with rows of 768 and 512 bytes, at a share of 0.77, went with 2.7 us; rows of 2 KB at a share of 0.30 with none.
